# First head of a cross-attention: who copies the queries, and in what order scores, second queries and mixing run

## The edit

- The copy of the first head's queries to `q_sb` goes from ACT to DVE, ahead of DVE's first low parts of the context.
- The first head's projected queries go to bank 4 of PSUM instead of bank 2, so that the scores of batch row 0 can be started in both of their banks.
- Scores of batch row 0: the products with the high part of the queries for both halves, then those with the low part for both. Scores of batch row 1: the products with the high part of the context for both halves, then those with its low part.
- The second head's queries come on PE ahead of the first transposes of the probabilities, and their projection ahead of the first mixing; ACT and DVE copy them sooner in their orders.
- Dummy products: 2 instead of 3 ahead of the first projection, 2 instead of 4 ahead of the mixer.

```diff
--- before.py
+++ after.py
@@ -245,7 +245,7 @@
         ACC = PS[:, 0, :]
         x_scores = [PS[:, 1:3, :].rearrange("p a n -> p (a n)"), PS[:, 3:5, :].rearrange("p a n -> p (a n)")]
         x_ctxo = [PS[:, 1, 0:DC], PS[:, 3, 0:DC]]
-        x_qp = PS[:, 2, :]
+        x_qp, x_qp0 = PS[:, 2, :], PS[:, 4, :]
         x_tr = [PS[:, 5, :], PS[:, 6, :]]
         x_ma, x_mb = PS[:, 7, 0:256], PS[:, 7, 256:512]
         x_last = PS[:, 1, 0:256]
@@ -517,7 +517,7 @@
                 pe.wait_ge(q0_copied, j + 1)
                 for kc in range(KC):
                     w = slice(KD * 256 + kc * P, KD * 256 + (kc + 1) * P)
-                    i = mm(x_qp[:, kc * 256:(kc + 1) * 256].rearrange("p (b h q) -> p b h q", b=B, h=2), qk_sb[:, w],
+                    i = mm((x_qp if j else x_qp0)[:, kc * 256:(kc + 1) * 256].rearrange("p (b h q) -> p b h q", b=B, h=2), qk_sb[:, w],
                            q_sb[:].rearrange("p (h b q) -> p b h q", b=B, h=2), start=True, stop=True)
                 i.then_inc(qp_ready, 1)
 
@@ -619,27 +619,39 @@
             to_features(N_BANKS[1], nrm, norm_ready, 1)
             keep_warm(3, PS[:, 3, :])
             x_q_full(0)
-            keep_warm(3, PS[:, 5, :])
+            keep_warm(2, PS[:, 5, :])
             x_qproj_full(0)
             mm(ACC, ident[:], xt[:], start=True, stop=False, skip_group_check=True)
+            parts = [slice(n * 512, (n + 1) * 512) for n in range(2)]
             pe.wait_ge(H["qp"], 1)
-            pe.wait_ge(LO["cT"], 1)
-            part = x_scores[0][:, 0:512]
-            for kc in range(KC):
-                mm(part, qph[:, kc, 0, :], cTh[:, 0, kc, 0:512], start=(kc == 0), stop=False)
-                mm(part, qph[:, kc, 0, :], cTl[:, 0, kc, 0:512], start=False, stop=False)
+            for n, part in enumerate(parts):
+                pe.wait_ge(LO["cT"], n + 1)
+                for kc in range(KC):
+                    mm(x_scores[0][:, part], qph[:, kc, 0, :], cTh[:, 0, kc, part], start=(kc == 0), stop=False)
+                    mm(x_scores[0][:, part], qph[:, kc, 0, :], cTl[:, 0, kc, part], start=False, stop=False)
             pe.wait_ge(qp_copied, 1)
-            for kc in range(KC):
-                mm(part, qpl[:, kc, 0, :], cTh[:, 0, kc, 0:512], start=False, stop=(kc == KC - 1))
-            x_score(0, 0, [1])
-            x_score(0, 1)
+            for part in parts:
+                for kc in range(KC):
+                    i = mm(x_scores[0][:, part], qpl[:, kc, 0, :], cTh[:, 0, kc, part], start=False, stop=(kc == KC - 1))
+            i.then_inc(sc_ready, 1)
+            for n, part in enumerate(parts):
+                pe.wait_ge(H["cT"], 3 + n)
+                for kc in range(KC):
+                    mm(x_scores[1][:, part], qpl[:, kc, 1, :], cTh[:, 1, kc, part], start=(kc == 0), stop=False)
+                    mm(x_scores[1][:, part], qph[:, kc, 1, :], cTh[:, 1, kc, part], start=False, stop=False)
+            for n, part in enumerate(parts):
+                pe.wait_ge(LO["cT"], 3 + n)
+                for kc in range(KC):
+                    i = mm(x_scores[1][:, part], qph[:, kc, 1, :], cTl[:, 1, kc, part], start=False, stop=(kc == KC - 1))
+            i.then_inc(sc_ready, 1)
+            x_q_full(1)
             x_probT(0, 0)
-            x_q_full(1)
+            pe.wait_ge(s_max, 1)
+            x_qproj_full(1)
             pe.wait_ge(L["cx0"], 16)
             x_mix_full(0, 0)
             x_probT(0, 1)
             x_mix_full(0, 1)
-            x_qproj_full(1)
             pe.wait_ge(LO["cx"], 2)
             x_mix(0, 1, 0)
             x_mix(0, 1, 1)
@@ -677,7 +689,7 @@
 
             keep_warm(12, PS[:, 1, :])
             to_features(N_BANKS[2], nrm, norm_ready, 3)
-            keep_warm(4, PS[:, 1, :])
+            keep_warm(2, PS[:, 1, :])
             pe.wait_ge(L["vec"], 16)
 
             w0 = [V_BCDT + k * BCDT for k in range(KD)]
@@ -1112,7 +1124,7 @@
                 act_fn(pr[:, b, :], pr[:, b, :], ACT.Exp, bias=nbias[:, b:b + 1], scale=XS,
                        accum_out=xsum[:, b:b + 1]).then_inc(exp_done, 1)
 
-            def x_copies(j, what):
+            def x_copies(j, what, src=x_qp):
                 if what == 0:
                     act.wait_ge(q_ready, j - 1)
                     nc.scalar.copy(q_sb[:], x_scores[0][:, 0:256]).then_inc(q_copied, 1)
@@ -1121,7 +1133,7 @@
                     nc.scalar.copy(qTh[:], x_ma).then_inc(H["qT"], 1)
                 if what == 2:
                     act.wait_ge(qp_ready, j + 1)
-                    nc.scalar.copy(qph[:].rearrange("p a b q -> p (a b q)"), x_qp).then_inc(H["qp"], 1)
+                    nc.scalar.copy(qph[:].rearrange("p a b q -> p (a b q)"), src).then_inc(H["qp"], 1)
 
 
             nc.scalar.preload_act_table_set("natural_log_exp_and_others")
@@ -1140,27 +1152,23 @@
                 part = slice(half * 4, half * 4 + 4)
                 nc.scalar.copy(cxh[:, b, part], cx[:, b, part]).then_inc(H["cx"], 1)
 
-            def q_full_copy(j):
-                act.wait_ge(q0_ready, j + 1)
-                nc.scalar.copy(q_sb[:], x_ma).then_inc(q0_copied, 1)
-
             cT_high(0, 0)
             cT_high(0, 1)
-            q_full_copy(0)
-            x_copies(0, 2)
+            x_copies(0, 2, x_qp0)
             cT_high(1, 0)
             cT_high(1, 1)
             nT_high(1, 0, 4, nT)
             x_exp(0, 0)
+            act.wait_ge(q0_ready, 2)
+            nc.scalar.copy(q_sb[:], x_ma).then_inc(q0_copied, 1)
             for n in range(2):
                 act.wait_ge(pT_ready, n + 1)
                 nc.scalar.copy(pT0[:, n * 4:(n + 1) * 4, :].rearrange("p c q -> p (c q)"), x_tr[n]).then_inc(pT_copied, 1)
+            x_exp(0, 1)
             cx_high(1, 0)
-            x_exp(0, 1)
-            q_full_copy(1)
+            x_copies(1, 2)
             cx_high(1, 1)
             x_pT_high(0, 1)
-            x_copies(1, 2)
             vo_high(0)
             for half in range(2):
                 cx_high(0, half)
@@ -1521,9 +1529,9 @@
                 dve.wait_ge(H["qT"], j - 1)
                 low(qTl[:], x_ma, qTh[:]).then_inc(qT_copied, 1)
 
-            def x_qp_(j):
+            def x_qp_(j, src=x_qp):
                 dve.wait_ge(H["qp"], j + 1)
-                low(qpl[:].rearrange("p a b q -> p (a b q)"), x_qp, qph[:].rearrange("p a b q -> p (a b q)")).then_inc(qp_copied, 1)
+                low(qpl[:].rearrange("p a b q -> p (a b q)"), src, qph[:].rearrange("p a b q -> p (a b q)")).then_inc(qp_copied, 1)
 
             def cx_low(b, half, n):
                 dve.wait_ge(H["cx"], n)
@@ -1567,9 +1575,11 @@
 
             for half in range(2):
                 V.tensor_copy(nT[:, half * 2:half * 2 + 2], features(1, half)).then_inc(nT_first, 1)
+            dve.wait_ge(q0_ready, 1)
+            V.tensor_copy(q_sb[:], x_ma).then_inc(q0_copied, 1)
             cT_low(0, 0)
             cT_low(0, 1)
-            x_qp_(0)
+            x_qp_(0, x_qp0)
             dve.wait_ge(L["mask"], 16)
             settled(V.tensor_scalar(madd, mask8, -MASKED, MASKED, ALU.mult, ALU.add))
             cT_low(1, 0)
@@ -1580,11 +1590,11 @@
             x_max(0, 1)
             x_recip(0, 0)
             cx_low(1, 0, 1).then_inc(LO["cx"], 1)
+            x_qp_(1)
             cx_low(1, 1, 2).then_inc(LO["cx"], 1)
             x_recip(0, 1)
             x_pT(0, 1)
             x_co(0, 0)
-            x_qp_(1)
             vo_low(0)
             x_co(0, 1)
             cx_low(0, 0, 3)
```

## What the kernel has to compute

```python
# x (2, 64, 512); context (2, 1024, 256); 16 query heads on 8 key/value heads of 128
x = x + xattn(layernorm(x), context, mask, Wq, Wk, Wv, Wo)
x = x + mamba2_and_experts(layernorm(x), ...)
x = x + attention_and_experts(layernorm(x), ...)

def xattn(h, c, mask, Wq, Wk, Wv, Wo):
    q = h @ Wq; k = c @ Wk; v = c @ Wv          # per head, k and v shared by two query heads
    a = softmax(where(mask, q @ k.T / sqrt(128), -inf))
    return (a @ v) @ Wo
```

## The kernel as it stood

| what | value |
| --- | --- |
| time, median of 3 | 624.04 us |
| profiled execution, its time and span | 625.02 us, span 623.3 us |
| PE, PEld busy | 612.3 us (98%), 502.1 us (81%) |
| DVE, ACT busy | 514.9 us (83%), 417.7 us (67%) |
| chain that ended last | PE 88%, DVE 5%, ACT 2%, issue 2%, DMA 2%; dummy products (L477) 2% |
| second head's queries (L512), 16 products on PE | 20.52, 1.95 us |
| query weights `qk_sb`, 640 KB, issue to landing | 3.9 us |

### One profiled run, no edit

The page is one execution under the profiler, slowest core; times in us unless marked ns, Lnnn a source line. Parts: engine busy times, 40 slices in busy tenths (PEclk is TensorE's granted clock), DMA queues, the critical chain, the costliest instruction groups (busy, mean ns, idle before and its releaser), DMA issues.

```text
span 623.3 us, 9380 instructions
## 1 busy us (share of the span) xinstructions
PE 612.3 (98%) x3222; PEld 502.1 (81%) x3222; DVE 514.9 (83%) x734; ACT 417.7 (67%) x547; POOL 11.6 (2%) x24
## 2 busy tenths in 40 slices
PE   8999999999999999999999999999999999999997
PEld 7888999998986788888888888686766788888886
DVE  4776666566798899999999997798757899999996
ACT  4645544555364888888888886466465887877874
POOL 1000000000400000000000000000000000000000
PEclk9999999999999999999999999999999999999999
DMA  8572222201834799999999999675644799999990
GB/s 315 204 304 84 84 84 84 65 19 44 355 150 170 279 364 352 358 350 353 367 344 349 365 351 348 255 282 211 261 135 174 283 358 363 359 370 361 368 357 22
DMA packets 26661, 160.53 MB, mean 258 GB/s; under 512 B 3344, under 2 KB 3472, under 8 KB 10768
## 3 DMA queue, kind: packets, MB, share of 16 engines
q1 hardware_dynamic: 26496, 159.99, 68.8%
q10 hardware_dynamic: 144, 0.26, 0.2%
HBM read 159.97 MB, written 0.26 MB: 257 GB/s over the span
## 4 chain that ended last, share of the span: by engine, by line
PE 88%; DVE 5%; ACT 2%; issue 2%; DMA 2%; SPq 0%; DVEq 0%; ACTq 0%
PE PS L454 22%; PE PS L456 22%; PE PS L455 22%; PE PS L928 4%; PE PS L826 2%; PE PS L542 2%; PE PS L477 2%; PE PS L865 2%; DMA cT<-in_ctxT 1%; PE PS L1003 1%; PE PS L705 1%; PE PS L774 1%; DVE ring_low L1459 1%; PE PS L901 1%; DMA qk_sb<-in_qk 1%
## 5 line engine op out<-in xcount | busy, mean ns | idle before, releaser
L1459 DVE TENSOR_TENSOR ring_low<-ring,high 128x2048 fp32r<-128x2048 f32 (+1 forms) x139 | 280.6, 2019 | 3.6 <-ACT high L1059 3.4
L1059 ACT CAST high<-ring 128x2048 fp32r<-128x2048 f32 (+1 forms) x137 | 232.7, 1703 | 7.6 <-PE PS L819 3.7
L454 PE MATMUL PS<-high,nTl 128*128 128x512 f32 x296 | 122.0, 412 | 0.6 <-DVE ring_low L1459 0.6
L456 PE MATMUL PS<-ring_low,nTh 128*128 128x512 f32 x296 | 116.1, 392 | 0.0
L455 PE MATMUL PS<-high,nTh 128*128 128x512 f32 x296 | 115.7, 391 | 0.0
L454 PE MATMUL PS<-high,hTl 128*128 128x512 f32 x182 | 71.1, 391 | 0.0
L456 PE MATMUL PS<-ring_low,hTh 128*128 128x512 f32 x182 | 71.1, 390 | 0.0
L455 PE MATMUL PS<-high,hTh 128*128 128x512 f32 x182 | 70.8, 389 | 0.0
L456 PEld LDWEIGHTS PS<-ring_low,nTh 128*128 128x128 f32 x296 | 55.6, 188 | 12.4
L454 PEld LDWEIGHTS PS<-high,nTl 128*128 128x128 f32 x296 | 55.7, 188 | 10.6 <-issue 0.5
L455 PEld LDWEIGHTS PS<-high,nTh 128*128 128x128 f32 x296 | 55.9, 189 | 9.7
(11 more groups left out here) (292 smaller groups left out, 998.0 us busy)
## 6 DMA issues: line engine op xcount, KB each, us to landing
ring<-in_w SPq DMA_DIRECT2D x64, 1024.0 KB, 4.8
ring<-in_gu SPq DMA_DIRECT2D x33, 1024.0 KB, 7.2
ring<-in_dn SPq DMA_DIRECT2D x33, 512.0 KB, 7.1
ring<-in_wq SPq DMA_DIRECT2D x8, 1024.0 KB, 4.9
ring<-in_wo SPq DMA_DIRECT2D x8, 1024.0 KB, 4.8
qk_sb<-in_qk SPq DMA_DIRECT2D x8, 640.0 KB, 3.9
vo_sb<-in_vo SPq DMA_DIRECT2D x8, 640.0 KB, 3.8
ring<-in_in_w SPq DMA_DIRECT2D x4, 1024.0 KB, 8.6
```

What stands on the lines that cost most here:

```text
L454: mm(dst, sl, mh, start=start, stop=False, **kw)
L456: return mm(dst, sh, ml, start=False, stop=stop, **kw)
L1059: nc.scalar.copy(high[:, c % HIGHS, 0:n], ring[:, c % SLOTS, 0:n]).then_inc(hi_ready, 1)
L1459: return V.tensor_tensor(dst, src, hi.bitcast(F32), ALU.subtract)
```

## Timing with the edit

The edit hardly moved the run time (-0.22%).

The kernel after takes 622.66 us (622.18 to 622.97, 13 runs) against 624.04 us before (623.62 to 625.09, 13 runs): ratio 0.9978, 95% interval 0.9971 to 0.9985, or 1.38 us less. Its profiled execution has a span of 620.7 us. The span before was 623.3 us, 2.6 us more, but that execution took 625.02 us, 1 us over its kernel's median; the two traces must be compared by stretches, not by their ends.

A forecast was written before the change was run, and what follows sets the result against it. The first head was taken as bound by a DVE, ACT and PE relay, and before that by the second batch row's context arrival. Sum: 624.04 - 0.85 (first head) - 0.3 (dummies) = 622.9 us, range 622.1 to 623.9.

The forecast's parts named there:

- The first head: First head up to the wait of PE that ended at 34.19: ends 0.85 us sooner, kept behind it.
- the dummy products: Ahead of the mixer: two dummy products fewer, at most 0.5 us, counted as 0.3 us.
- the forecast head start: First head: DVE takes the first query copy, so ACT and PE move on about 1.5 us sooner.
- which transfer and which engine limit: First head: batch row 1's context arrival still limits; DVE, through with the mask, starts low parts at 13.95, not 14.56.
- the forecast 0.6: First head: first maximum, its exponential and its transposes come 0.6 us sooner.
- the low probabilities, not PE, would release the mixing: Split mixing: PE ready at about 25.4, low probabilities start at 26.1, so mixing starts near 26.8 instead of 27.32.
- the value weights' low part behind it when the mixing ends: End of mixing, near 30.0: VectorE has this behind it and scales the context at 30.05 instead of 30.90.
- The term that was too long: Low probabilities on DVE: start at 26.1 instead of 25.95, behind the second projected queries of 0.69 us.
- this term's discount: Dummies ahead of the mixer: 0.3 us counted of at most 0.5, since DVE's low parts are needed soon after.
- The rival that didn't come: First transposes: second query weights land 2.5 us late, about 1.5 us lost, some 624.9 us; slower by over 0.2%: 0.08.

## Afterwards

### Why the prediction was right, and where it was wrong

The change takes 1.38 us off 624.04 us, and 1.14 were forecast (622.9 us, range 622.1 to 623.9; 622.66 measured). The first head was given 0.85 and the dummy products 0.3. The runs and traces put the parts at about 0.95 for the head (1.38 less 0.43) and 0.43 for the dummies. The main cause is in the first head, in VectorE's queue: before, VectorE waited 0.85 us for the projected queries and later 0.64 and 0.47 us for the second projected queries and the value weights, and in the kernel after it has none of these waits. This has two halves of about equal size, about 0.5 us each.

The sizes of the parts rest on stretches of traces. The totals alone hardly give them: against before the kernel after has a ratio of 0.9971 to 0.9985 (95% interval), and the kernels with one part undone lie at 0.9976 to 0.9996 (copy), 0.998 to 0.9998 (order of the second queries), 0.9981 to 0.9999 (dummies) and 0.9985 to 1.0004 (score order), so that the first three intervals overlap with its own. Nor do the parts add up, since some need each other.

**First half: the queries no longer stand behind a transfer.** Before, ScalarE copied the first queries, but its queue had the cast of the second half of batch row 0's context ahead of the copy, and that cast waited for its transfer. The chain of waits of the kernel before shows it:

```profile
2.20 7.32 DMA cT<-in_ctxT
...
9.54 1.04 ACT high L1136
10.59 0.28 ACT q_sb L1145
...
10.91 1.15 PE PS L520 x4
```

And its timeline, with VectorE's wait for the projected queries:

```profile
9.54 1.04 ACT L1136 CAST high<-cT 128x1024 fp32r<-128x1024 f32 x1 [0.35 <-DMA cT<-in_ctxT]
10.50 0.37 ACT L1145 COPY q_sb<-PS 128x256 f32<-128x256 f32 x1
...
12.70 0.69 DVE L1459 TENSOR_TENSOR qpl<-PS,qph 128x512 fp32r<-128x512 f32 x1 [0.85 <-ACT qph L1124]
```

The projection started 4.00 us behind PE's start on the first queries (10.91 - 6.91) and starts 2.46 us behind it in the kernel after (9.61 - 7.15): the forecast head start of about 1.5 us is there. Take the stretch from PE's start on the first queries to VectorE's first maximum of the scores. With ScalarE copying it was 9.14, 9.54 and 9.93 us in three traces in which ScalarE took up the second half of row 0 at 1.61, 2.23 and 2.63 us behind the queries. With VectorE copying it was 8.91, 8.86, 9.00, 9.34 and 9.15 us in five traces in which that was at 1.12, 1.62, 1.69, 1.74 and 2.79 us: it hardly follows the arrival any more (the 9.34 has a late mask in it, below). The Trainium skill's page "PSUM — Partial Sum Buffer", section "Engine vs sequencer instructions", says that ScalarE's and VectorE's queues are strict FIFO; by that rule a copy whose input is ready waits behind a cast that isn't, and the trace agrees: PE was through with the queries near 8.9 us (6.91 plus 1.95) and ScalarE copied them at 10.50. The copy put back on ScalarE in the kernel after gave 623.27 us. The copy moved to VectorE in the kernel before, and nothing else, gave 623.71 us, a difference from before that its interval doesn't separate from none (0.9984 to 1.0002).

**The step that failed: which transfer and which engine limit.** The prediction said that the copy's head start meets the arrival of batch row 1's context, which leaves 0.6 of 1.5 us, and that VectorE is through with the mask by then. The limit was another: in all eight traces, before included, VectorE's low parts of row 1 start 1.25 or 1.26 us behind the start of its mask operation, straight behind it. In the kernel after ScalarE had the first cast of row 1 done near 13.3 us, and the low parts started at 13.78. There the mask operation itself (12.52) started just as both VectorE came free (12.42) and the mask's own transfer landed (issued at 3.66 us, 8.8 us to land). In the trace of the kernel with four dummies ahead of the mixer again, whose first head is that of the kernel after, VectorE waits for that transfer in plain sight, until 12.73:

```profile
12.43 2.00 ACT L1148 CAST high<-cT 128x1024 fp32r<-128x1024 f32 x2 [1.27 <-DMA cT<-in_ctxT]
...
12.73 1.23 DVE L1584 TENSOR_SCALAR spare<-spare 128x2048 f32<-128x2048 uint8 x1 [0.51 <-DMA spare<-in_mask]
```

The low parts came 0.78 us sooner in the two traces, not 0.6. The mistake was to take one arrival of one execution as a fixed time (12.88 us for row 1; the seven other traces have 12.03 to 12.74) and to overlook that the transfer of row 0's second half stood in the chain too. At an early arrival of that half the copy is worth 0.1 to 0.3 us (9.14 against 9.00 and 8.86), at a late one 0.8 (9.93 against 9.15), and about 0.5 in the medians (1.38 less 0.43 and 0.47). That this came near the forecast 0.6 is in part luck, as the reason given for it did not hold.

**Second half: the second queries ahead of the transposes.** The prediction said that the low probabilities, not PE, would release the mixing, that the mixing would hardly gain from the order, and that VectorE would have the value weights' low part behind it when the mixing ends. That is what happened. The split mixing starts 10.44 us behind the first maximum with the new order and 10.46 us behind it without, but the scaling of the context comes at 13.59 us instead of 14.04, and head 1's last wait of PE (the one that ended at 34.19 us before) ends at 16.88 instead of 17.32. Before, VectorE had come late to the value weights, behind a wait for the second projected queries:

```profile
29.49 1.49 DVE L1459 TENSOR_TENSOR vol<-vo_sb,voh 128x1280 fp32r<-128x1280 f32 x1 [0.47 <-ACT voh L1095]
```

Only the size was off: some 0.25 us were in the sum, 0.44 to 0.47 were measured. The term that was too long is the start of the low probabilities: 26.1 us by the estimate, which is 9.86 behind the maximum forecast for 16.24, and 9.62 measured (25.68 - 16.06). The traces agree closely here: 16.88 us in both that have the whole new head, 17.32 to 17.35 in the four without the new place of the second queries. The kernel with this order undone took 623.17 us, 0.51 more.

This half needs two other parts of the change. With the old order of the scores the second queries ended so late that they held the transposes, the stretch was 17.72 us, and the kernel took 623.69 us, hardly less than before; the new order of the scores alone took 624.02 us. With the copy back on ScalarE the scores started late, and the stretch was 17.30 us. In the kernel after there is nothing to spare: PE was busy without a wait from the scores through the second queries to the transposes at 18.81 us, and the exponential ended at 18.76.

**The dummy products.** They were given 0.3 us, at most 0.5, because the split products behind them need VectorE's low parts. (Two thirds of the 0.83 us of three dummies would be 0.55.) Nothing was absorbed: PE's products ran one behind the other up to the mixer's large ones, which start 3.58 us behind the norm instead of 4.01. The step that failed is this term's discount; the measured size is 0.43 us, close to the 0.45 by which the dummies' own row shrank (1.06 to 0.61). With four of them again the kernel took 623.29 us, 0.63 more. PE's granted clock was 1.00 in that stretch with two and with four, so the removed work cost no clock.

**The rival that didn't come.** The strongest way to a slower kernel was that the second query weights land late and PE holds the transposes behind them. They were asked for at 10.78 us instead of 12.08, and the second queries started at 16.98, right behind the scores, with no wait for a transfer; the slowest of the three loads of these weights in that part of the trace took 5.6 us, and 10.78 plus 5.6 is 16.4. The loss that was feared for the weights did show when the scores were late instead: with the old order of the scores the transposes started at 19.66, though the exponential had ended near 18.7.

What stays open: from head 1's last wait to the mixer's norm the traces take 129.51 us before and 128.99 after, while the six other kernels, with the same loop, lie between 129.2 and 129.4. One of the six has the same code as the kernel after up to that norm and took 129.42, so this half microsecond doesn't follow the change; it is in the difference of the two spans and not counted above.

### What to carry to other kernels

An engine's queue is part of the data path: when a short copy that others need stands behind an operation that waits for a transfer, give it to the engine whose queue has nothing ahead of it. Expect a gain that grows with the lateness of the transfer (here 0.1 to 0.3 us at an early one, 0.8 at a late one), up to the next limit, here the mask. Filling a wait of PE with later work pays only if that work ends before the wait does, so what stands ahead of it may have to be shortened first; here the new order of the scores gave nothing without the second queries in their new place, and these a loss of 0.4 us in their stretch without the new order of the scores. And read from the trace what the filled-in work releases downstream: the split mixing started no sooner behind the maximum, but VectorE was through with the next operands before the mixing ended.

### What the runs showed that was not expected

The same transfers, issued by the same rows up to 3.8 us into the span, are taken up by ScalarE at times that differ widely between executions: the cast of row 0's second half starts at 8.27, 8.36, 8.53, 8.68, 8.72, 9.17, 9.54 and 10.19 us in eight traces. In the kernel after the DMA engines were busy all the time from 9.0 to 17.4 us (share 1.01, 393 GB/s). The mask is a transfer of 256 KB; in the kernel before ScalarE issued it at 3.53 us and it took 9.1 us to land. The Trainium skill's page "DMA: Bandwidth & Descriptors", section "Issuing engines are not separate DMA queues", says that transfers started by different engines run on the same 16 DMA engines and interleave; the trace agrees, with 9.1 us for the mask beside the large loads against 2.6 us for `x`, which has the same size and was issued first. A single trace's arrival is therefore good to about 1 us here, nearly the size of the whole effect.
